# Loading the feed-forward weights in the stage of the preceding layer norm

## The diff under test

The three weight tiles and two of the stage's semaphores move into an object that is made ahead of `ln_1` and lives until both layer norms are done. `ln_1` gets this object as its `setup`: in its block GpSimd clears `w1s` and `wvs`, and SyncE loads `w2s` at once and the four other pieces after the clears. The feed forward keeps its wait for all five loads, and has no work for GpSimd and SyncE any more. The object has its own set of semaphores, which is given back, with a clear and a barrier, behind `ln_2`.

```diff
--- before.py
+++ after.py
@@ -998,6 +998,14 @@
                         at = tk.n * h + TB * j
                         sp.dma_start(taug[0:C, at:at + TB], dst[rows(h), tk.cols(j)]).then_inc(augmented, 16)
                 sp.wait_ge(augmented, 16 * HALVES * NB)
+        elif setup is not None:
+            @block.gpsimd
+            def _(pool):
+                setup.clear(pool)
+
+            @block.sync
+            def _(sp):
+                setup.load(sp)
 
 
 def values_width(hd):
@@ -1722,9 +1730,38 @@
                 finish(dve, ps[rows(b), n % 4, 0:TB], bo, j, b).then_inc(finished, 1)
 
 
-def gated_feed_forward(nc, core, tk, y, x1, w1, wv, w2):
-
-    F = w1.shape[1]
+class FeedForwardWeights:
+
+
+    LOADS = 2 * HALVES + 1
+
+    def __init__(self, nc, ctx, w1, wv, w2):
+        held = StageSemaphores(nc, ctx)
+        self.given, self.F = (w1, wv, w2), w1.shape[1]
+        self.here, self.cleared = held("ff_w_here"), held("ff_cleared")
+
+        def sb(what, shape):
+            return ctx.enter_context(nc.sbuf_tensor(f"ff_{what}", shape, F32))
+        self.w1s, self.wvs = sb("w1s", [P, HALVES, self.F]), sb("wvs", [P, HALVES, self.F])
+        self.w2s = sb("w2s", [P, self.F // P, C])
+
+    def clear(self, pool):
+        pool.memset(self.w1s[:], 0.0).then_inc(self.cleared, 1)
+        pool.wait_ge(self.cleared, 1)
+        pool.memset(self.wvs[:], 0.0).then_inc(self.cleared, 1)
+
+    def load(self, sp):
+        w1, wv, w2 = self.given
+        sp.dma_start(self.w2s[:], w2.rearrange("(f k) c -> k f c", f=self.F // P)).then_inc(self.here, 16)
+        sp.wait_ge(self.cleared, 2)
+        for b in range(HALVES):
+            sp.dma_start(self.w1s[rows(b), b, :], w1).then_inc(self.here, 16)
+            sp.dma_start(self.wvs[rows(b), b, :], wv).then_inc(self.here, 16)
+
+
+def gated_feed_forward(nc, core, tk, y, x1, weights):
+
+    F = weights.F
     FH = F // P
     RING = 3
     B, NB, TB = HALVES, tk.blocks, tk.block
@@ -1737,34 +1774,19 @@
 
         def sb(what, shape, dt=F32):
             return ctx.enter_context(nc.sbuf_tensor(f"ff_{what}", shape, dt))
-        w_here, up_ready, gelu_done, gated_done, down_ready, added = map(
-            sem, ("w_here", "up_ready", "gelu_done", "gated_done", "down_ready", "added"))
-        cleared = sem("cleared")
-        w1s, wvs = sb("w1s", [P, B, F]), sb("wvs", [P, B, F])
-        w2s = sb("w2s", [P, FH, C])
+        w_here = weights.here
+        up_ready, gelu_done, gated_done, down_ready, added = map(
+            sem, ("up_ready", "gelu_done", "gated_done", "down_ready", "added"))
+        w1s, wvs, w2s = weights.w1s, weights.wvs, weights.w2s
         gelu, gated = sb("gelu", [P, RING, TB]), sb("gated", [P, 2 * B, TB])
         pu = ctx.enter_context(nc.psum_tensor("ff_pu", [P, RING, 2, 512], F32))
         pd = ctx.enter_context(nc.psum_tensor("ff_pd", [P, 2, 512], F32))
         items = [(j, f, b) for j in range(NB) for f in range(FH) for b in range(B)]
         block = ctx.enter_context(nc.Block())
 
-        @block.sync
-        def _(sp):
-            sp.wait_ge(cleared, 2)
-            for b in range(B):
-                sp.dma_start(w1s[rows(b), b, :], w1).then_inc(w_here, 16)
-                sp.dma_start(wvs[rows(b), b, :], wv).then_inc(w_here, 16)
-            sp.dma_start(w2s[:], w2.rearrange("(f k) c -> k f c", f=FH)).then_inc(w_here, 16)
-
-        @block.gpsimd
-        def _(pool):
-            pool.memset(w1s[:], 0.0).then_inc(cleared, 1)
-            pool.wait_ge(cleared, 1)
-            pool.memset(wvs[:], 0.0).then_inc(cleared, 1)
-
         @block.tensor
         def _(pe):
-            pe.wait_ge(w_here, 16 * (2 * B + 1))
+            pe.wait_ge(w_here, 16 * weights.LOADS)
 
             def up(n):
                 j, f, b = items[n]
@@ -2226,8 +2248,9 @@
                 dve.scalar_tensor_tensor(R2[r, c], part, bias[r, :], T2[r, c], ALU.add, ALU.add)
                 return dve.tensor_scalar(Y[r, c], part, bias[r, :], None, ALU.add)
             attention_output(nc, core, ALL, "o2", 32, normed, d["a2_out"], d["a2_out_b"], to_y)
-            layer_norm(nc, core, ALL, "ln_1", R2, X1, gain=lg[:, 0:1], shift=lg[:, 1:2])
-            gated_feed_forward(nc, core, ALL, Y, X1, d["a2_w1"], d["a2_wv"], d["a2_w2"])
+            weights = FeedForwardWeights(nc, own, d["a2_w1"], d["a2_wv"], d["a2_w2"])
+            layer_norm(nc, core, ALL, "ln_1", R2, X1, gain=lg[:, 0:1], shift=lg[:, 1:2], setup=weights)
+            gated_feed_forward(nc, core, ALL, Y, X1, weights)
             layer_norm(nc, core, ALL, "ln_2", X1, X2, gain=lg[:, 2:3], shift=lg[:, 3:4], onto=True)
```

## The computation

```python
def _L2_attn_ref(x, w_qkv, w_out, b_out, w1, wv, w2, ln1_g, ln1_b, ln2_g, ln2_b):
    ...
    y = o @ w_out.T + b_out
    x1 = _layernorm(y + x, ln1_g, ln1_b)
    ff = jax.nn.gelu(y @ w1.T, approximate=False) * (y @ wv.T)   # w1, wv: 256 x 64
    ff = ff @ w2.T                                               # w2: 64 x 256
    return _layernorm(ff + x1, ln2_g, ln2_b)
```

## Where the time went without the edit

| what | us |
|---|---|
| time, median of 3 runs (lowest to highest) | 2395.29 (2394.64 to 2400.13) |
| profiled execution, its own time | 2393.04 |
| span of its slowest core (all cores) | 2391.3 (2378.4 to 2391.3) |
| busy in the span: PE / DVE / ACT / POOL | 2105.5 / 1613.6 / 1357.6 / 1140.4 |
| first weight load of `ln_1`, start | 1745.08 |
| first clear of a feed-forward weight tile, start | 1763.73 |
| first multiply of the feed forward, start | 1769.45 |

### Its profile

How to read it: one execution, slowest core, us unless ns; L and a number is a source line. 1 busy time by engine, 2 the same in 40 slices (tenths; PEclk the granted TensorE clock), 3 DMA queues, 4 the chain that set the end, 5 groups by cost and what they waited for, 6 DMA issues and landing times. The chain is left out here.

```text
span 2391.3 us, 45996 instructions; the slowest of 8 cores (2378.4 to 2391.3 us)
## 1 busy us (share of the span) xinstructions
PE 2105.5 (88%) x15641; PEld 1307.9 (55%) x15641; DVE 1613.6 (67%) x3990; ACT 1357.6 (57%) x3011; POOL 1140.4 (48%) x1039
## 2 busy tenths in 40 slices
PE   7799999448999999999999999999486898999984
PEld 4577777236655555555555555555144555555542
DVE  4687888366777777787777778786044664777742
ACT  2688888202666666666666666666212553366661
POOL 3112110000999999889999999999402002000000
PEclk7899999556999999999999999999776997799995
DMA  5222231112112212031221202110203001122101
GB/s 175 39 48 45 45 55 29 28 33 54 36 30 58 50 41 67 11 79 27 62 51 41 67 15 79 27 55 13 82 29 70 1 1 23 16 32 29 26 20 26
DMA packets 101009, 102.61 MB, mean 43 GB/s; under 512 B 71287, under 2 KB 89496, under 8 KB 97768
## 3 DMA queue, kind: packets, MB, share of 16 engines
q1 hardware_dynamic: 100776, 99.67, 18.5%
HBM read 44.37 MB, written 26.63 MB: 30 GB/s over the span
## 5 line engine op out<-in xcount | busy, mean ns | idle before, releaser
L1624 DVE TENSOR_REDUCE a_part_max<-a_psM 128x1 f32<-128x448 f32 (+1 forms) x1600 | 983.8, 672 | 297.7 <-PE a_psM L1490 296.9
L1597 ACT ACTIVATE a_prob<-a_psS 128x448 f32<-128x448 f32 (+1 forms) x1800 | 821.7, 541 | 363.8 <-PE a_psS L1504 358.7
L1504 PE MATMUL a_psS<-a_QS,a_KS 97*128 97x448 f32 (+1 forms) x1800 | 675.7, 392 | 9.8 <-DMA a_QS<-a_neg 5.5
L1490 PE MATMUL a_psM<-a_KS,a_QS 96*128 96x448 f32 (+1 forms) x1792 | 662.2, 392 | 20.0 <-DVE a_part_max L1624 14.1
L1398 POOL TENSOR_TENSOR a_sums<-a_sums,a_prob 128x448 f32<-128x448 f32 x448 | 521.7, 1165 | 64.3
L1398 POOL TENSOR_TENSOR a_sums<-a_prob 128x448 f32<-128x448 f32 x448 | 511.1, 1161 | 34.9 <-ACT a_prob L1597 34.8
L1504 PEld LDWEIGHTS a_psS<-a_QS,a_KS 97*128 97x128 f32 x1800 | 340.1, 191 | 266.8 <-ACT a_prob L1597 142.4
L1519 PE MATMUL a_psO<-a_prob,a_V 128*32 128x448 f32 (+1 forms) x3456 | 399.5, 545 | 0.0
L1490 PEld LDWEIGHTS a_psM<-a_KS,a_QS 96*128 96x128 f32 (+1 forms) x1792 | 336.4, 192 | 112.3 <-DVE a_part_max L1624 75.4
L525 ACT ACTIVATE na_S<-na_S,na_low 112x280 f32<-112x280 f32 x448 | 223.3, 524 | 42.2 <-DVE na_low L557 40.0
L459 PE MATMUL na_psT<-ident,na_S 112*100 112x112 f32 (+1 forms) x1344 | 203.1, 264 | 17.6 <-ACT na_probT L513 12.0
(11 more groups left out here) (282 smaller groups left out, 1864.9 us busy)
## 6 DMA issues: line engine op xcount, KB each, us to landing
scratch_a_part<-a_O SPq DMA_DIRECT2D x56, 224.0 KB
a_sides<-scratch_a_part SPq DMA_DIRECT2D x8, 1568.0 KB, 7.4
scratch_na_qk<-room SPq DMA_DIRECT2D x14, 448.0 KB, 4.4
na_QS<-scratch_na_qk SPq DMA_DIRECT2D x64, 98.0 KB
na_KS<-scratch_na_qk SPq DMA_DIRECT2D x64, 98.0 KB
a_KS<-a_k_hi SPq DMA_DIRECT2D x16, 392.0 KB, 5.1
a_QS<-a_q_hi SPq DMA_DIRECT2D x16, 392.0 KB, 6.3
scratch_a_den<-a_D SPq DMA_DIRECT2D x224, 1.8 KB
```

The lines of the kernel that those rows point to most:

```text
L1490: mm = pe.matmul(psM[0:QC, bank + i, 0:KB], QS[u % qk.bufs][SPLIT_ROWS, QC * c:QC * (c + 1)], KS[u % qk.bufs][SPLIT_ROWS, KB * kb:KB * (kb ...
L1504: pe.matmul(psS[:, n % RING, 0:TB], KS[u % qk.bufs][r, P * c:P * (c + 1)], QS[u % qk.bufs][r, TB * s:TB * (s + 1)], start=True, stop=True) ...
L1597: act.activation(prob[:, n % PROBS, :], psS[:, n % RING, 0:TB], ACT.Exp, scale=scale).then_inc(exp_done, 1)
L1624: dve.tensor_reduce(part_max[0:QC, seg[0] % 2, at:at + len(pairs)], psM[0:QC, bank:bank + len(pairs), 0:KB], AX.X, ALU.max).then_inc(item_ ...
```

## Measured

Change in run time: -0.47%.

| | kernel before | changed kernel | ratio (95% interval) |
|---|---|---|---|
| first comparison, median us | 2395.64 | 2384.32 | 0.9953 (0.9938 to 0.9969) |
| second, another occasion | 2395.16 | 2385.61 | 0.9953 (0.9933 to 0.9973) |
| third, another chip | 2391.47 | 2386.79 | 0.9981 (0.9970 to 0.9993) |

The medians contain disturbed executions, which the ratios leave out. The kernel became faster: by 0.47% (11.3 us) in the first comparison and in the second, by 0.19% (4.5 us) in the third. 5.2 us had been forecast.

What follows compares the result with a forecast made beforehand. TensorE was taken to bound the kernel where the change acts, first by standing idle for the weight loads. Removing 5.7 us of wait and adding 0.5 us of barrier gave 2395.3 - 5.2 = 2390.1 us, range 2386.5 to 2394.5 (8 in 10).

Steps and rivals of the forecast that it cites:

- 5.2 us had been forecast: Whole kernel: removed wait of 5.7 us less 0.5 us for the added barrier, 0.22% less time.
- The wait, whose removal was forecast to bring 5.7 us: Opening of the feed forward: TensorE starts at about 1763.7 instead of 1769.45 us, which removes 5.7 us.
- No new wait in the layer norm: Layer norm ahead of the feed forward: its 18 us hold the clears and loads, and none of its engines waits for them.
- One more barrier, estimated at 0.5 us: Added return of semaphores with a barrier: costs 0.5 us, estimated from whole stage changes of 0.74 and 0.95 us.
- The clock at the start of the feed forward, expected to rise after the same slow start: Feed forward's first six TensorE passes: as slow as before, 3.79 us or 0.63 us each, only earlier.
- the 2 us of further gain: Feed forward's start: shorter idleness lets the clock rise at once, up to 2 us more gained, time 2388 us.
- the loss of 11 us: Feed forward: clock rises later, some 40 passes slow instead of 6, 2401 us; chance of slower 0.06.
- that everything outside the wait and the barrier would take the same time: Rest of the program: given no term in the sum 2395.3 - 5.2 = 2390.1 us.
- within 0.3%: Whole kernel: time changes by no more than 0.3%, chance 0.69, against 0.25 for faster and 0.06 for slower.

## Afterwards

### Why the prediction found the mechanism and missed the time

**The main cause.** The kernel became faster because TensorE no longer waits for the weights of the feed forward at the opening of its stage. From the layer norm's last VectorE operation to the first multiply it was 6.69 us before and 0.99 us after, in the mean of the eight cores: 5.70 us. With the clears and loads put back into the feed forward's block, and all else of the change kept, the gap was 6.12 us again, and the kernel took 6.9 us more (3.2 to 10.6) than the changed kernel measured beside it; against the kernel before it was 0.17% and 0.04% faster in two measurements, and neither interval excludes no difference. With the wait of the kernel before lengthened by 5.8 us, the kernel was 6.0 us slower (ratio 1.0025, 1.0010 to 1.0040). So the wait counts with about its full length, whether it is removed, put back or lengthened.

**The wait, whose removal was forecast to bring 5.7 us: right.** It was read as TensorE's first multiply (1769.45 us) less the moment at which the stage opens for any engine (1763.73 us). The measured 5.70 us agree.

**No new wait in the layer norm: right.** Its 18 us had room for all loads: on the slowest core the last was issued at 1756.99 us, and the first use came at 1773.31 us. The layer norm itself took 17.2 to 17.9 us in the profiles of the changed kernel, where it had been 17.7 and 17.9 us. The Trainium skill's "DMA: Bandwidth & Descriptors", section "Rules for kernel authors", has this as a rule: issue the load early, compute, and wait on its semaphore late, so that the fixed cost overlaps. The trace agrees with 5.70 us removed. The section "Anatomy of one DMA — SWDGE (gpsimd) path" of the same page of the Trainium skill puts a DMA's fixed cost at about 2.0 us, fitted on loads issued by GpSimd. Three loads of `w2` in a chain, issued by SyncE, took 1.94 us each here, all told.

**One more barrier, estimated at 0.5 us: nearly right.** It measured 0.4 us. With two semaphores and their barrier added to the kernel before and nothing else, the time did not move measurably (ratios 0.9991 and 0.9995, both with 1 inside the interval). Not in the sum was about 1 us in the layer norm ahead of the mixture: 5 of 24 profiled cores saw the clock rise early there without the extra barrier, and none of 56 with it. In the profiles the stretch from the first layer norm to the mixture became 4.6 us shorter (94.50 to 89.88 us, each a mean of its profiles), where the sum had 5.2.

**The clock at the start of the feed forward, expected to rise after the same slow start: right.** The first six multiplies, slower than the later ones, took 3.56 us against 3.79 us, and the mean granted clock of the stage was 0.95 against 0.94. Neither the 2 us of further gain nor the loss of 11 us came.

**The step that failed: that everything outside the wait and the barrier would take the same time, so that 2395.3 less 5.2 gives 2390.1 us, with 2386.5 to 2394.5 us around it.** This term was put at nothing without a reason. The first comparison gave 2384.32 us, below the range, and a gain of 11.3 us (7.4 to 14.9 by the interval), which is 0.47% where "within 0.3%" had been held likeliest. The wait and the barrier, the two terms that had a price, measured 5.70 - 0.40 = 5.3 us; 6 us came on top from a place that no run shows. What the runs do show is that the rest of the program is not one number. The kernel before had medians of 2395.16, 2394.46 and 2391.47 us on three occasions, each on another chip. Its neighbourhood attention takes about 350 or about 353.5 us: a stop of 1.4 to 3.6 us with a spell of lower clock behind it came in five of ten profiled executions, and once in every kernel that was profiled just twice. The projections just ahead of that attention, the same code in all kernels, took 53.4 to 58.8 us in the mean of the cores. The ratio of the same two kernels was 0.9953, 0.9953 and 0.9981. A range of 4 us to either side was too narrow for this, and the single number from three executions, on which it was centred, says little to 4 us.

**What stays open.** In two of three comparisons some 6 us of the 11 are located nowhere, and their cause stays open. They are hardly in the wait: its measured price is about one to one, and even the top of that interval, 9.6 us for 5.8, is below 11.3. The object and its barrier without the early loading had a ratio of 0.9983 beside the second comparison, which is 4 us of the 11, and 0.9996 on another chip. Two readings are left for these 4 us: the luck of that occasion, or an effect of the changed placement of the program's code that this chip showed and the other did not. The 6 us did not come back in the third comparison. In the five profiles of the two kernels, all that lies outside the stretch from the first layer norm to the mixture took 2289.4 and 2283.4 us before, and 2287.6, 2283.0 and 2287.9 us after, in the mean of the cores: no steady gain is seen there, but five executions that spread by 6 us can't exclude one. The spread of executions and of chips would explain the 6 us, but this is argued and not shown, since no run holds the executions still. What agrees with the mechanism is the gain of the third comparison, 4.5 us (1.7 to 7.2 us by the interval), against the 5.3 us located in the traces.

### What to carry to other kernels

Weights that a stage needs at once belong into an earlier stage with idle DMA queues and an idle GpSimd; the gain is the gap at the seam, read as the first use less the opening of the stage, and the barrier that the longer life of a tile may add (0.4 us here) is taken off. When a measured gain is twice the located one, compare all cores stage by stage, profile both kernels again before explaining it, and lengthen the suspected wait as well as removing it: its price per microsecond tells whether the rest can be its doing. A gain of 0.2% on a kernel of 2.4 ms is at the size of what occasions and chips change, so give such a forecast a range that holds this too.

### What the runs showed of the hardware that was not expected

TensorE can stop in the middle of a row of transposes, with nothing that the profile shows it to wait for. In the profiled execution of the kernel before that has the stop, no code fetch was seen from 173 to 182 us, while data kept the DMA engines 48% busy there; two fetches then came on each of two queues from 182 us on, and TensorE resumed at 184.90 us. Right behind, the granted clock was at 0.63 in the mean of 4 us, of which it spent 3 at the lower of its two levels. Before and during the stop it had been at 1.00, as these busy times by engine of the same core show:

```profile
core 4: us, PE busy (x) PEld busy (x) DVE busy (x) ACT busy (x) POOL busy (x), PEclk, DMA share, GB/s
175.70:184.70 9.00, 6.30 (x89) 5.28 (x87) 6.50 (x38) 7.32 (x18) 0.00 (x0) 1.00 0.41 75
184.70:188.70 4.00, 3.80 (x39) 3.14 (x39) 1.48 (x8) 1.01 (x3) 3.03 (x5) 0.63 0.02 6
```

The whole cost was 3.5 us: 353.7 us in the mean of the five profiles with the stop, 350.2 us in the five without. The Trainium skill's "Runtime: NRT & Kernel Launch", section "Instruction fetch mechanics", says that code is refilled in blocks of 16 KiB and that crossing such a boundary is mostly hidden. The fetches here fit the size (0.02 MB for one), and five of ten profiles agree that it is hidden; in the other five one was late, by about 7 us on all eight cores. What delayed it is open. Data transfers alone do not decide it: in the second profile of the kernel before they kept the DMA engines 50.0% busy at the same place of the stage, and the fetch came in time.
